# Layer 0 attention: order of the q and k products, and empty products in TensorE's pauses before the first gates

## The chip, the cores and the metric

One core of one Trainium2 chip runs the kernel in a single launch. The metric is the device time in microseconds, the median of several executions. Beside the plain runs there is one profiled execution, whose trace gives the starts and durations used below. TensorE is called PE in the rows, VectorE DVE, ScalarE ACT, GpSimd POOL and SyncE SP.

## What is computed

The reference is a block of two layers on `x` (4 batches, 256 tokens, 256 features) with a context of 4 x 256 x 128. Each layer adds a gated cross attention and then a gated mixture of experts:

```python
x = x + tanh(g_xattn[0]) * L0_xattn(layernorm(x), ctx, Wq, bq, Wk, bk)
x = x + tanh(g_ffn[0])   * L0_ffn(layernorm(x), ...)     # 8 experts, top 2, and a shared one
x = x + tanh(g_xattn[1]) * L1_xattn(layernorm(x), ctx, ...)   # 16 heads
x = x + tanh(g_ffn[1])   * L1_ffn(layernorm(x), ...)     # 64 experts, top 6, and a shared one

def L0_xattn(logits, features, Wq, bq, Wk, bk):
    query, key = features @ Wq.T + bq, features @ Wk.T + bk
    energy = query @ key.T                       # per batch, 256 x 256
    return logits @ softmax(energy).T
```

The change lies in layer 0's attention and in the stretch up to the gates of its experts.

## The kernel before

The code is written engine by engine, each engine's instructions in a fixed order, with semaphores between the engines. An instruction that waits holds everything behind it on its engine. Nothing is moved by a scheduler.

Layer 0's attention goes as follows. SP loads half of `x`, then the weights, the transposed context `ctxT_sb` (128 features by 1024 tokens), the other half of `x`, the gains and all else. TensorE projects q and k: four products of 128x512 (L1206), q of tokens 0 to 511, q of 512 to 1023, then k likewise, into banks 0 to 3. ACT adds the bias as it takes each bank to `qT0` or `kT0` (L591); it has first waited for the gains and taken their tanh (`tg`, L572). After the fourth it makes a rounded copy of the context for layer 1, `ctxh` (L580), and POOL then computes the rest, `ctxl` (L446). `energy(b)` (L1213) makes the scores of batch b in bank b % 2. For each batch DVE takes the row maxima (`max0`, L818 and L820), ACT the exponentials (`exp0`, L600), DVE normalizes (`norm0`, L825 and L827), TensorE transposes (`att_turn`, L1223), ACT copies to `attT` (`att_evac`, L608), TensorE multiplies with the transposed, normalized `x` (`attend`, L1233), and DVE adds the result to `X` (`x1`, L834). `ln_turn(k, half)` (L1191) transposes the k-th normalized `x` into banks 4 to 7, and `xt_evac` on ACT and DVE (L576, L804) copies it to `XT`.

The second layer norm and the experts follow: `ln_turn(1, 0)`, the eight products of `gates0(0)` (L1291, 8 columns each), `up0(0, 0, 0)` (the first half of the shared expert's first product, twelve products of 128x512 on lines L1258 to L1260, here as `XBh`, `XBl`, `w13h`, `w13l`), `ln_turn(1, 1)`, `gates0(1)`, `up0(0, 0, 1)`. ACT rounds `XT` to `XBh`; DVE (first half, L859) and POOL (second half, L470) compute the rest, `XBl`. On POOL the reciprocal roots of the second layer norm (`rstd`, L438) stand behind two splits of the shared expert's weights (`w13l`, `w2l`, L452 and L458), and these behind ACT's copies `w13h` and `w2h`, which stand behind the last `att_evac`.

`clear(target)` (L1201) is a product of one row of zeros with 512 zeros in bf16, written over a whole bank. Before, it stands only ahead of the expert loop, four times.

Of the kernel before, what the change touches and what calls it, by code (L numbers as in the profile page):

```python
# [22 lines left out]
ACT = mybir.ActivationFunctionType  # L23
# [8 lines left out]
C = 128  # L32
# [16 lines left out]
AUX = 16  # L49
ROW = D + AUX  # L50
PAST = 8.0 * T
W_PARTS = 48


# [19 lines left out]
def flamingo(nc, x, ctxT, mask, g_xattn, g_ffn, wqk0, bqk0, gate0T, w13_0, w2_0,  # L74
# [12 lines left out]
    with ExitStack() as ctx:  # L87
        place = {}

        def sb(name, shape, dt=F32):  # L90
            place[name] = -(-nc.sbuf_base // 32) * 32
            return ctx.enter_context(nc.sbuf_tensor(name, shape, dt))

        def sem(name):
            return ctx.enter_context(nc.semaphore(name))

        bank = [ctx.enter_context(nc.psum_tensor(f"bank{i}", [P, 512], F32)) for i in range(8)]
# [15 lines left out]
        ctxT_sb = sb("ctxT_sb", [C, T])  # L113

        wqk_sb = sb("wqk_sb", [C, 2 * C])
# [68 lines left out]
        count = sb("count", [1, E1])  # L184
# [21 lines left out]
        def over(name, shape, host, skip=0):  # L206
# [24 lines left out]
        s_zero = sem("s_zero")  # L231
# [8 lines left out]
        s_qk, s_qke, s_en, s_nm0, s_e0, s_att, s_tA, s_atev, s_xm, s_x1 = (sem(n) for n in (  # L240
            "s_qk", "s_qke", "s_en", "s_nm0", "s_e0", "s_att", "s_tA", "s_atev", "s_xm", "s_x1"))
# [153 lines left out]
        def _(pool):  # L395
# [32 lines left out]
            pool.memset(pad_aux[:, 0:AUX - 1], -1.0).then_inc(s_const, 1)  # L428
            pool.memset(pad_aux[:, AUX - 1:AUX], PAST).then_inc(s_const, 1)
            pool.memset(aux[:, :, 14:AUX], 0.0).then_inc(s_const, 1)  # L430
# [139 lines left out]
        def _(act):  # L570
# [14 lines left out]
                copy(raw(woh, u), raw(wo_sb, u), s_woh)  # L585


            for i in range(4):
                act.wait_ge(s_qk, i + 1)
                dst = (qT0, kT0)[i // 2]  # L590
                act.activation(dst[:, (i % 2) * 512:(i % 2) * 512 + 512], bank[i][:, :], ACT.Identity,  # L591
                               bias=bqk_sb[:, i // 2:i // 2 + 1]).then_inc(s_qke, 1)
            copy(ctxh[:, :], ctxT_sb[:, :], s_ch)

# [588 lines left out]
        def _(pe):  # L1183
            mm, turn = pe.matmul, pe.transpose

            def ln_turn(k, half, base=4):
                for jj in range(4):
                    j = half * 4 + jj
                    pe.wait_ge(s_xn, NT * k + j + 1)
                    for c in range(KD):  # L1190
                        last = turn(bank[base + 2 * c + half][:, jj * P:(jj + 1) * P], XN[:, j, c * P:(c + 1) * P], ident[:, :])  # L1191
                last.then_inc(s_lt, 1)

            def xt_wait(k, half):
                pe.wait_ge(s_xtA, 2 * k + half + 1)
                pe.wait_ge(s_xtV, 2 * k + half + 1)
# [3 lines left out]
            def clear(target):  # L1200
                mm(target, zero16[0:1, 0:P], zero16[0:1, 0:512], start=True, stop=True)  # L1201


            pe.wait_ge(s_ctx, 48)
            for i in range(4):
                mm(bank[i][:, :], wqk_sb[:, (i // 2) * C:(i // 2 + 1) * C], ctxT_sb[:, (i % 2) * 512:(i % 2) * 512 + 512],  # L1206
                   start=True, stop=True).then_inc(s_qk, 1)

            def energy(b):
                if b >= 2:  # L1210
                    pe.wait_ge(s_e0, 2 * (b - 2) + 2)
                for c in range(2):
                    last = mm(bank[b % 2][:, c * S:(c + 1) * S], qT0[:, b * S + c * P:b * S + (c + 1) * P],  # L1213
                              kT0[:, b * S:(b + 1) * S], start=True, stop=True)
                last.then_inc(s_en, 1)

            def att_turn(b):
                pe.wait_ge(s_att, 2 * b + 2)
                if b >= 2:
                    pe.wait_ge(s_atev, b - 1)  # L1220
                for n in range(2):
                    for m in range(2):
                        last = turn(bank[2 + b % 2][:, n * S + m * P:n * S + (m + 1) * P],  # L1223
                                    att[:, b % 2, m, n * P:(n + 1) * P], ident[:, :])
                last.then_inc(s_tA, 1)

            def attend(b):
                pe.wait_ge(s_atev, b + 1)
                if b >= 2:
                    pe.wait_ge(s_x1, b - 1)  # L1230
                for c in range(2):
                    for n in range(2):
                        last = mm(bank[4 + b % 2][:, c * S:(c + 1) * S], XT[:, n, b * S + c * P:b * S + (c + 1) * P],  # L1233
                                  attT[:, b % 2, n * S:(n + 1) * S], start=(n == 0), stop=(n == 1))
                last.then_inc(s_xm, 1)

            pe.wait_ge(s_qke, 4)
            energy(0)
            energy(1)
            pe.wait_ge(s_const, 13)  # L1240
            ln_turn(0, 0)
            ln_turn(0, 1)
            att_turn(0)
            energy(2)
            att_turn(1)
            energy(3)
            xt_wait(0, 1)
            attend(0)
            attend(1)
            att_turn(2)  # L1250
            attend(2)
            att_turn(3)
            attend(3)

# [29 lines left out]
            def gates0(half):  # L1286
                xt_wait(1, half)
                pe.wait_ge(s_g0, 16)
                for j in range(4 * half, 4 * half + 4):
                    for c in range(KD):  # L1290
                        last = mm(bank[4][:, j * E0:(j + 1) * E0], XT[:, c, j * P:(j + 1) * P], gate0_sb[:, c, :],  # L1291
                                  start=(c == 0), stop=(c == KD - 1))
                return last

            pe.wait_ge(s_x1, 3)
            ln_turn(1, 0)
            gates0(0)
            pe.wait_ge(s_e0, 2 * B)
            pe.wait_ge(s_xbl, 1)
# [192 lines left out]
            def up1(l, k, u):  # L1492
                t = l * E1 + k * GRING + u
                pe.wait_ge(s_w1[u % RING], (l * (E1 // RING) + k * (GRING // RING) + u // RING + 1) * W_PARTS)
                pe.wait_ge(s_gT, t + 1)
# [98 lines left out]
```

## Time and profile before

| what | value |
|---|---|
| median of 3 runs | 674.51 us (671.68 to 675.33) |
| the profiled execution's own time | 675.12 us |
| its span, from first to last instruction | 673.3 us |
| TensorE products / VectorE / GpSimd / ScalarE busy | 561.1 / 408.4 / 288.7 / 281.4 us |
| mean granted TensorE clock | 0.928 |

The span is what the rows are read in; 1.8 us of the execution's own time lie around it. Busy times are a mean over stages that have different limits. Only the first 65 us concern this change, and there the order of the chain counts, not the busy share. [...] A matmul of f32 is recorded as two instructions.

### The profile page before, as it was taken

The numbers are of one execution on the slowest core, as the hardware profiler recorded it, in microseconds if no ns is written. First come the engines' busy times: TensorE is split into PE (matmuls) and PEld (weight loads), VectorE is DVE, ScalarE is ACT, GpSimd is POOL, SyncE is SP. The second block draws the span as 40 slices with busy tenths as digits, with TensorE's granted clock in tenths as the row PEclk, the third lists the DMA queues.
The fourth block names the chain that finished last, engine by engine and source line by source line (L and its number), as shares of the span: only waits on it lengthen the run. The fifth ranks groups of instructions, "written<-read, shape, count | busy, mean of one in ns | idle before, by whom it ended". The sixth has DMA issues, their size and how long they took to land.

```text
span 673.3 us, 13295 instructions
## 1 busy us (share of the span) xinstructions
PE 561.1 (83%) x3667; PEld 490.5 (73%) x3667; DVE 408.4 (61%) x1443; ACT 281.4 (42%) x741; POOL 288.7 (43%) x351
## 2 busy tenths in 40 slices
PE   5767999947999999999999987846788888887870
PEld 2556888846899999999999986335676677676640
DVE  4647545464788878888788887762344444443445
ACT  3314353315766666766667660202222232222210
POOL 5022555422424242433334321205667777776520
PEclk9977999977999999999999997977899999999985
DMA  8100663000101010010100001113667777776376
GB/s 283 44 1 13 161 127 110 0 0 0 40 2 41 0 39 20 19 39 0 39 0 0 1 2 63 47 44 106 207 189 233 223 231 228 225 236 208 109 232 205
DMA packets 48700, 63.38 MB, mean 94 GB/s; under 512 B 8202, under 2 KB 35917, under 8 KB 48672
## 3 DMA queue, kind: packets, MB, share of 16 engines
q1 hardware_dynamic: 42400, 47.68, 23.8%
q0 software_dynamic: 6272, 15.35, 7.1%
q8 instruction: 14, 0.23, 0.1%
q14 instruction: 14, 0.11, 0.1%
HBM read 54.24 MB, written 10.85 MB: 97 GB/s over the span
## 4 chain that ended last, share of the span: by engine, by line
PE 56%; DVE 14%; DMA 13%; issue 11%; POOL 3%; ACT 1%; SPq 1%; POOLq 0%; DVEq 0%; ACTq 0%
PE bank L1258 14%; PE bank L1260 12%; PE bank L1259 12%; DMA Sb<-rows_d,idx_now 5%; DMA G<-rows_d,idx_now 4%; PE bank L1355 4%; PE bank L1507 4%; PE bank L1331 2%; DMA work<-y_d 2%; PE bank L1498 2%; DVE work L1175 2%; PE bank L1489 2%; PE bank L1450 1%; POOL y_d L549 1%; DVE yw L1104 1%
## 5 line engine op out<-in xcount | busy, mean ns | idle before, releaser
L500 POOL TENSOR_SCALAR Pr<-Pr,rs,flag 128x256 f32<-128x256 f32 x128 | 69.8, 555 | 121.6 <-DVE rs L954 121.6
L1104 DVE TENSOR_SCALAR yw<-bank,gate_of 128x256 f32<-128x256 f32 x64 | 30.9, 484 | 90.5 <-PE bank L1507 90.5
L549 POOL DMA_INDIRECT y_d<-yw,dest x64 | 65.3, 1020 | 34.0 <-issue 18.1
L1498 PE MATMUL bank<-gT,w_sb 128*88 128x128 f32 x512 | 69.8, 281 | 0.9 <-ACT gT L758 0.9
L1498 PEld LDWEIGHTS bank<-gT,w_sb 128*88 128x88 f32 x512 | 64.8, 163 | 7.5 <-ACT gT L758 2.0
L1507 PE MATMUL bank<-w_sb,hT 88*128 88x256 f32 x256 | 68.1, 389 | 0.8 <-DVE yw L1104 0.8
L688 ACT ACTIVATE Pr<-Sm,nmx 128x256 f32<-128x256 f32 x128 | 64.3, 506 | 10.6 <-DVE nmx L949 7.4
L762 ACT ACTIVATE hT<-bank 88x256 f32<-88x256 f32 x64 | 24.3, 379 | 91.4 <-PE bank L1498 80.5
L580 ACT ACTIVATE PrTh<-bank 128x512 fp32r<-128x512 f32 x64 | 39.2, 613 | 39.6 <-PE bank L1355 39.6
L946 DVE CUSTOM_DVE_ANT_0 Sm<-bank,maskb 128x256 f32<-128x256 f32 x128 | 49.2, 422 | 9.2 <-PE bank L1260 7.7
L1507 PEld LDWEIGHTS bank<-w_sb,hT 88*128 88x128 f32 x256 | 44.5, 194 | 5.2 <-issue 1.2
L928 DVE TENSOR_TENSOR OTl<-bank,OTh 128x256 fp32r<-128x256 f32 x64 | 26.5, 414 | 34.6 <-ACT OTh L580 34.6
L758 ACT ACTIVATE gT<-bank 128x256 f32<-128x256 f32 x64 | 24.5, 382 | 48.0 <-PE bank L1489 47.4
L541 POOL DMA_INDIRECT G<-rows_d,idx_now x32 | 31.3, 978 | 29.7 <-DVE idx_now L1082 18.6
L928 DVE TENSOR_TENSOR PrTl<-bank,PrTh 128x512 fp32r<-128x512 f32 x64 | 43.7, 683 | 0.2 <-ACT PrTh L580 0.2
L1258 PE MATMUL bank<-Kh,Qh 128*128 128x256 f32 x128 | 39.4, 308 | 4.7 <-DVE nmx L949 2.1
L1355 PE MATMUL bank<-ident,Pr 128*128 128x128 f32 x256 | 38.9, 275 | 2.0 <-POOL Pr L500 1.9
L464 POOL TENSOR_TENSOR hbl<-work,hbh 128x512 fp32r<-128x512 f32 x18 | 23.2, 1291 | 39.0 <-ACT hbh L580 39.0
L1258 PE MATMUL bank<-XTh,wqh 128*128 128x256 f32 x128 | 39.4, 308 | 0.0
L1258 PE MATMUL bank<-PrTh,Vh 128*128 128x256 f32 x128 | 38.8, 303 | 0.0
L1258 PE MATMUL bank<-woh,OTh 128*128 (+1 forms) x128 | 36.3, 284 | 2.1 <-DVE OTl L928 1.3
L580 ACT ACTIVATE OTh<-bank 128x256 fp32r<-128x256 f32 x64 | 24.2, 378 | 30.4 <-PE bank L1260 30.2
(229 smaller groups left out, 1695.5 us busy)
## 6 DMA issues: line engine op xcount, KB each, us to landing
w_sb<-in_w SPq DMA_DIRECT2D x64, 176.0 KB
w_sb<-in_w SPq DMA_DIRECT2D x64, 160.0 KB
work<-y_d SPq DMA_DIRECT2D x24, 256.0 KB, 4.4
Sb<-score_d SPq DMA_DIRECT2D x8, 512.0 KB, 10.2
wqkv_sb<-in_wqkv SPq DMA_DIRECT2D x8, 384.0 KB, 3.0
w_sb<-in_w SPq DMA_DIRECT2D x9, 256.0 KB, 6.8
wo_sb<-in_wo SPq DMA_DIRECT2D x8, 256.0 KB, 3.0
w_sb<-in_w SPq DMA_DIRECT2D x9, 128.0 KB, 6.1
```

The lines of the kernel that those rows point to most:

```text
L500: pool.tensor_scalar(Pr[:, p, c, :], Pr[:, p, c, :], rs1[:, p, c:c + 1], flag[:, b:b + 1], ALU.mult, ALU.mult).then_inc(s_P, 1)
L549: pool.indirect_dma_start(y_d, bass.IndirectOffsetOnAxis(ap=dest[u % RING][:, 0:1], axis=0), yw[u % RING][:, :], None, bounds_check=K1 * T ...
L580: act.activation(dst, src, ACT.Copy).then_inc(sem, 1)
L688: act.activation(Pr[:, p, c, :], Sm[:, p, c, :], ACT.Exp, bias=nmx1[:, p, c:c + 1], scale=SCALE, accum_out=sm1[:, p, c:c + 1]).then_inc(s_ ...
L928: dve.tensor_tensor(dst, src, hi, ALU.subtract).then_inc(sem, 1)
L946: tally.mark(dve.tensor_tensor_reduce(Sm[:, p, c, :], bank[p][:, c * S:(c + 1) * S], maskb[:, b, :], 1.0, -3e38, ALU.add, ALU.max, mx1[:, ...
L1258: mm(dst, ah, bh, start=start, stop=False, **more)
L1259: mm(dst, ah, bl, start=False, stop=False, **more)
L1260: return mm(dst, al, bh, start=False, stop=stop, **more)
L1355: last = turn(bank[2][:, sc * S + tc * P:sc * S + (tc + 1) * P], Pr[:, hh, tc, sc * P:(sc + 1) * P], ident[:, :])
L1498: last = mm(bank[2 + u % 2][0:IH, i * CAP:(i + 1) * CAP], w1_sb[:, u % RING, c, i * IH:(i + 1) * IH], gT[:, u % 2, c * CAP:(c + 1) * CAP], ...
L1507: last = mm(bank[6 + u % 2][:, 0:D], hT[:, u % 2, c * CAP:(c + 1) * CAP], w2e_sb[:, u % RING, c, :], start=(c == 0), stop=(c == 1))
```

## The change

In the new kernel the four projections go to banks 2, 4, 3 and 5 (`QK_BANK`), and TensorE makes q of the first 512 tokens, k of the first 512 and q of the second 512; then come `energy(0)` and `energy(1)`, which wait only for the first two to have been taken to `qT0` and `kT0`; then k of the second 512. ACT takes the banks in the same order. `ln_turn(0, ...)`, which writes banks 4 to 7, waits for all four. `fill(count, target)` issues `clear` that many times into one bank that holds nothing needed: 14 ahead of the projections (after a wait for `zeros`), 4 after `ln_turn(0, 1)`, 3 before `att_turn(2)`, 5 before `attend(2)`, 5 before `att_turn(3)`, 3 before `attend(3)`, 8 after it, and 7 between `ln_turn(1, 0)` and `gates0(0)`: 49 in all.

```diff
+QK_BANK = (2, 4, 3, 5)
...
-            for i in range(4):
-                act.wait_ge(s_qk, i + 1)
+            for n, i in enumerate((0, 2, 1, 3)):
+                act.wait_ge(s_qk, n + 1)
                 dst = (qT0, kT0)[i // 2]
-                act.activation(dst[:, (i % 2) * 512:(i % 2) * 512 + 512], bank[i][:, :], ACT.Identity,
+                act.activation(dst[:, (i % 2) * 512:(i % 2) * 512 + 512], bank[QK_BANK[i]][:, :], ACT.Identity,
...
+            def fill(count, target):
+
+                for _ in range(count):
+                    clear(bank[target][:, :])
+
+            pe.wait_ge(s_zero, 1)
+            fill(14, 7)
             pe.wait_ge(s_ctx, 48)
-            for i in range(4):
-                mm(bank[i][:, :], wqk_sb[:, (i // 2) * C:(i // 2 + 1) * C], ctxT_sb[:, (i % 2) * 512:(i % 2) * 512 + 512],
+            def project_qk(i):
+                mm(bank[QK_BANK[i]][:, :], wqk_sb[:, (i // 2) * C:(i // 2 + 1) * C], ctxT_sb[:, (i % 2) * 512:(i % 2) * 512 + 512],
                    start=True, stop=True).then_inc(s_qk, 1)
+
+            for i in (0, 2, 1):
+                project_qk(i)
 
             def energy(b):
                 if b >= 2:
                     pe.wait_ge(s_e0, 2 * (b - 2) + 2)
+                pe.wait_ge(s_qke, 2 if b < 2 else 4)
...
-            pe.wait_ge(s_qke, 4)
             energy(0)
             energy(1)
+            project_qk(3)
             pe.wait_ge(s_const, 13)
+            pe.wait_ge(s_qke, 4)
             ln_turn(0, 0)
             ln_turn(0, 1)
+            fill(4, 3)
             att_turn(0)
...
             attend(1)
+            fill(3, 7)
             att_turn(2)
+            fill(5, 7)
             attend(2)
+            fill(5, 7)
             att_turn(3)
+            fill(3, 7)
             attend(3)
+            fill(8, 7)
...
             ln_turn(1, 0)
+            fill(7, 7)
             gates0(0)
```

At the start of TensorE's program there stood, in the kernel before (the context is `ctxT_sb`, q and k lie in `work`, `s_ctx` counts the loads and `s_qke` the banks taken by ACT):

```order
L1206 MATMUL bank<-ctxT_sb,wqk_sb 128x512 [waits s_ctx]
L1206 MATMUL bank<-ctxT_sb,wqk_sb 128x512 x3
L1213 MATMUL bank<-work 128x256 [waits s_qke]
L1213 MATMUL bank<-work 128x256 x3
L1191 MATMUL bank<-ident,XN 128x128 [waits s_xn,s_const]
```

and in the changed kernel, whose line numbers are higher by 1 to 12 here, there stands on TensorE at the same place:

```order
L1202 MATMUL bank<-zeros 128x512 [waits s_zero]
L1202 MATMUL bank<-zeros 128x512 x13
L1214 MATMUL bank<-ctxT_sb,wqk_sb 128x512 [waits s_ctx]
L1214 MATMUL bank<-ctxT_sb,wqk_sb 128x512 x2
L1225 MATMUL bank<-work 128x256 [waits s_qke]
L1225 MATMUL bank<-work 128x256
L1225 MATMUL bank<-work 128x256 [waits s_qke]
L1225 MATMUL bank<-work 128x256
L1214 MATMUL bank<-ctxT_sb,wqk_sb 128x512
L1192 MATMUL bank<-ident,XN 128x128 [waits s_xn,s_qke,s_const]
```

The scores of the first two batches moved ahead of the last projection, and the wait for all four banks moved to the first transposes of `XN`.

From the third batch of the attention to the first gates, TensorE's rows before were these (`ident,att` is `att_turn`, `attT,XT` is `attend`, `gate_sb,XT` is `gates0`):

```order
L1223 MATMUL bank<-ident,att 128x128 x4
L1233 MATMUL bank<-attT,XT 128x256 x4
L1223 MATMUL bank<-ident,att 128x128 x4
L1233 MATMUL bank<-attT,XT 128x256 x4
L1191 MATMUL bank<-ident,XN 128x128 x8
L1291 MATMUL bank<-gate_sb,XT 128x8 x8
```

and in the changed kernel TensorE has there:

```order
L1202 MATMUL bank<-zeros 128x512 x3
L1235 MATMUL bank<-ident,att 128x128 x4
L1202 MATMUL bank<-zeros 128x512 x5
L1245 MATMUL bank<-attT,XT 128x256 x4
L1202 MATMUL bank<-zeros 128x512 x5
L1235 MATMUL bank<-ident,att 128x128 x4
L1202 MATMUL bank<-zeros 128x512 x3
L1245 MATMUL bank<-attT,XT 128x256 x4
L1202 MATMUL bank<-zeros 128x512 x8
L1192 MATMUL bank<-ident,XN 128x128 x8
L1202 MATMUL bank<-zeros 128x512 x7
L1310 MATMUL bank<-gate_sb,XT 128x8 x8
```

Nothing changed places there; empty products stand between all of the steps, the second five of them directly behind `attend(2)` and ahead of `att_turn(3)`.

## Rows read from the trace of the kernel before

**Rows 1.** The page, part 2: granted TensorE clock in 40 slices of 16.8 us, in tenths.

```profile
PEclk9977999977999999999999997977899999999985
```

**Rows 2.** Timeline of PE, 7 to 24 us: start us, us, engine, line, operation.

```profile
7.63 6.61 PE L1206 MATMUL bank<-ctxT_sb,wqk_sb 128*128 128x512 f32 x8 [7.63 <-DMA ctxT_sb<-in_ctxT]
15.01 1.99 PE L1213 MATMUL bank<-work 128*128 128x256 f32 x8 [0.78 <-ACT work L591]
...
21.12 0.66 PE L1223 MATMUL bank<-ident,att 128*128 128x128 f32 x4 [2.37 <-DVE att L827]
...
23.78 3.62 PE L1233 MATMUL bank<-attT,XT 128*128 128x256 f32 x16
```

**Rows 3.** Timeline of ACT, 10 to 19 us.

```profile
10.00 0.20 ACT L572 ACTIVATE tg<-gains 128x4 f32<-128x4 f32 x1 [7.98 <-DMA gains<-in_g_ffn]
10.11 0.67 ACT L591 ACTIVATE work<-bank,bqk_sb 128x512 f32<-128x512 f32 x1
...
14.86 1.05 ACT L580 ACTIVATE ctxh<-ctxT_sb 128x1024 fp32r<-128x1024 f32 x1
```

**Rows 4.** Timeline of DVE, 10 to 46 us.

```profile
10.96 2.84 DVE L799 TENSOR_SCALAR XN<-X,moments,rstd 128x256 f32<-128x256 f32 x8
16.18 0.69 DVE L818 TENSOR_REDUCE mx<-bank 128x2 f32<-128x512 f32 x1 [2.39 <-PE bank L1213]
16.91 1.45 DVE L820 TENSOR_SCALAR nmx<-mx 128x2 f32<-128x2 f32 x1
...
18.98 0.17 DVE L820 TENSOR_SCALAR nmx<-mx 128x2 f32<-128x2 f32 x1
19.06 1.28 DVE L804 COPY XT<-bank 128x512 f32<-128x512 f32 x2
...
20.45 0.61 DVE L827 TENSOR_SCALAR att<-att,rs 128x256 f32<-128x256 f32 x2
...
44.65 1.22 DVE L859 TENSOR_TENSOR XBl<-XT,XBh 128x1024 fp32r<-128x1024 f32 x1
```

**Rows 5.** Timeline of POOL, 0 to 19 us.

```profile
0.74 0.52 POOL L396 MEMSET zeros<- 128x512 f32 x1 [0.29 <-POOLq L1584]
...
15.99 2.35 POOL L446 TENSOR_TENSOR ctxl<-ctxT_sb,ctxh 128x1024 fp32r<-128x1024 f32 x1 [1.45 <-ACT ctxh L580]
```

**Rows 6.** Timeline of PE, 30 to 71 us.

```profile
30.36 3.60 PE L1233 MATMUL bank<-attT,XT 128*128 128x256 f32 x8 [1.68 <-ACT attT L608]
...
35.16 1.99 PE L1233 MATMUL bank<-attT,XT 128*128 128x256 f32 x8 [0.69 <-ACT attT L608]
39.34 1.31 PE L1191 MATMUL bank<-ident,XN 128*128 128x128 f32 x8 [2.19 <-DVE XN L799]
42.92 3.55 PE L1291 MATMUL bank<-gate_sb,XT 128*128 128x8 f32 x16 [2.27 <-issue]
46.33 0.77 PE L1258 MATMUL bank<-XBh,w13h 128*128 128x512 f32 x1
...
51.36 1.03 PE L1191 MATMUL bank<-ident,XN 128*128 128x128 f32 x8
53.22 2.42 PE L1291 MATMUL bank<-gate_sb,XT 128*128 128x8 f32 x16 [0.83 <-ACT XT L576]
...
62.47 1.02 PE L1201 MATMUL bank<-zeros 1*128 1x512 bf16 x4 [0.47 <-DVE S0T L885]
...
70.31 0.39 PE L1258 MATMUL bank<-XBh,w13h 128*128 128x512 f32 x1
...
70.54 0.40 PE L1259 MATMUL bank<-XBl,w13h 128*128 128x512 f32 x1
```

**Rows 7.** Busy time by stretch: PE, PEld, DVE, ACT, POOL (count), clock, DMA share, GB/s.

```profile
32.00:34.00 2.00, 2.00 (x7) 1.48 (x6) 0.00 (x0) 0.00 (x0) 0.00 (x0) 0.50 0.00 0
...
54.00:56.00 2.00, 1.65 (x11) 1.55 (x10) 2.00 (x4) 0.57 (x3) 1.65 (x1) 0.62 0.00 0
...
64.00:66.00 2.00, 1.56 (x4) 1.29 (x5) 1.83 (x4) 1.23 (x2) 0.78 (x1) 0.68 0.12 33
```

## The prediction

> **What bounds the kernel now.** I read the page first, for the granted clock by slices: it stands at 0.9 or more except in four places, and the first of these, two slices at 0.7 from 33 to 67 us, is where this change works [rows 1]. Then I read the timeline of each engine from 7 to 71 us, because here the engines take turns, and last the clock of single stretches. A reader should see three things.
>
> First, the page shows the full clock from the start, but the products say otherwise: four projections of 512 columns take 6.61 us, 1.65 each, while four score products of 256 columns take 1.99 with their drain, about 0.43 each [rows 2]. [...] By the page's 1.00 alone, the 14 products ahead of the projections could gain nothing.
>
> Second, ACT starts its first bias at 10.11, since it waits for the gains until 10.00 [rows 3], and DVE normalizes `X` until 13.80 before it can look at a score [rows 4]. These two stand ready to take over when the projections become shorter.
>
> Third, `attend(2)` takes 3.60 us at a clock of 0.50, where two of the same took 3.62 together [rows 2, 6, 7]. The gates take 3.55 us and the first expert product 5.03 (46.33 to 51.36); twelve products at 0.23 (the step from 70.31 to 70.54, in a slice at 0.9) would be 2.76 [rows 1, 6].
>
> **A: the start.** The 14 empty products wait for `zeros`, ready at 1.26 [rows 5]. At half the clock one costs 0.43 (twice the step of about 0.215 that four in 1.02 us with their drain give [rows 6]), so they end by 7.3, before the context at 7.63 [rows 2]: they cost nothing, and the projections should run at 0.85. Then I follow the new order. ACT takes the first two banks from 10.11 at some 0.63 each, to 11.4. Both score pairs run from 11.45 to 13.2 (4 x 0.43), the fourth projection to 14.05. ACT takes it by 14.75 and then copies `ctxh` for 1.05 [rows 3], to 15.8. Only then come the exponentials: the fourth projection, now last, still holds ACT. DVE does the two maxima between 13.8 and 15.5, ahead of POOL's `ctxl`, which now starts at about 15.85 and takes 2.35, to 18.2 [rows 4, 5]. TensorE's 16 transposes wait for the fourth bank and run from 14.8 to 16.7 (twice 1.03 less the drain [rows 6]); DVE's copies of `XT` end at 17.4, and the normalizing of batch 0 is wanted at 17.6.
>
> Before, a small DVE operation that met `ctxl` took 1.45 instead of 0.17 and ended with it, at 18.36 against 18.34 [rows 4, 5]. So normalizing should wait to 18.2 and end at 18.85; `att_turn(0)` starts at 18.9 instead of 21.12 [rows 2]. **A is -2.2.** If that wait is not met it is -2.8; if the fourth projection runs at half the clock and ACT's steps slip, -1.4. [...] The four empty products behind the transposes (0.9) lie within the remaining wait for the normalizing (16.7 to 18.9).
>
> **B: the third and fourth batch.** Up to `attend(1)` everything follows 2.2 earlier. The 3 and 5 products before `attend(2)` cost 0.65 and 1.1 and lie in waits; `attend(2)` itself waited 1.68 for `attT` [rows 6]. At the full clock it takes 1.81 instead of 3.60: -1.8. But before, `att_turn(3)` followed without a wait; now five empty products stand in front of it, 1.1 us on the path. **B is -0.7.** It passes on whole, because `attT`, `w13h`, POOL's splits and its reciprocal root, and `XN` follow `att_turn(3)` one by one. Behind it the 3 products (0.65) stand in a wait of 0.69, the 8 (1.75) in one of 2.19, the 7 (1.5) in one of 2.27 [rows 6]: nothing, as long as the clock is full.
>
> **C: gates and first expert product.** At the full clock the gates take at most 2.42, the time of the second set, whose end was already slow [rows 6, 7]. They end at 45.3 in the old times; the expert product waits for `XBl`, 44.65 + 1.22 = 45.87 [rows 4], so it starts 0.4 earlier. It takes 2.76 to 5.03, so C lies between -0.4 and -2.7. No empty product stands between the gates and it. In the second set the clock fell (0.62 in 54 to 56 [rows 7]) after eight transposes and gates. Here seven empty products stand between transposes and gates, so the fall should come later or not at all, but I can't place it. **I take -1.5, the middle.** `ln_turn(1, 1)` stands behind it on TensorE, and ACT's and POOL's work on the second half of `XBl` follow that, so C passes on whole. What comes then, the second gates and expert product, has no empty products: zero.
>
> DMA is not touched: no transfer moves, and SP's queue has none that waits for these steps before the router's scores.
>
> **Sum.** -2.2 - 0.7 - 1.5 = -4.4. The execution with the trace took 675.12 (673.3 of span and 1.8 around it), so 670.7; it lies 0.6 above the median of the runs, 674.51, so **670.1 us**, 0.65% less.
>
> **Rivals.**
> 1. *The clock stays full through the first expert product.* -2.8 - 0.7 - 2.7 = -6.2, 668.3. For it: busy TensorE from 35 us on. Against it: gates and transposes alone did not hold the clock in the second set.
> 2. *The start and the gates give little.* -1.4 - 0.7 - 0.4 = -2.5, 672.0, within 0.5%. For it: ACT and DVE are each next in line by less than a microsecond at several points; the clock falls in the gates.
> 3. *Empty products do not hold the clock: slower.* Each has one row of 128. The only place that has such products is 62.47, and soon behind it the clock fell (0.68 in 64 to 66 [rows 6, 7]), though there was a pause too. Then `attend(2)` stays at 3.60 and the five behind it cost 2.15; three cost 1.3 in a wait of 0.69, so +0.6; `attend(3)` goes from 1.99 to 3.6, +1.6; eight cost 3.45 in 2.19, +1.3; seven cost 3.0 in 2.27, +0.75. Sum +6.4, less 2.2 of the start: +4.2, 678.7. It decides from where `attend(2)` still runs at 0.50; with the clock full in part of the stretch, it is some 676.
>
> The three runs of before spread over 3.65 us, so part of the slow stretches may be shorter in other runs than in this trace; that moves each of these sums by about 1 us and has no chance of its own.
>
> **Chances.** Forecast 0.45, rival 1 0.15, rival 2 0.22, rival 3 0.18. The range reaches from rival 1 with a little under it, 667.8, to beyond rival 2, 674.0; it leaves out most of rival 3 and a small part below. Faster by over 0.5% (under 671.1, about what a measurement of this kernel can tell from no change): rival 1, and most of the forecast, 0.53. Within 0.5%: rival 2, the rest of the forecast and the mildest of rival 3, 0.32. Slower: 0.15.
>
> **What would show it.** A: projections of 0.85, `att_turn(0)` at about 18.9, a normalizing step of batch 0 that ends with `ctxl`. B: `attend(2)` in 1.8 at a clock of 1.00, `att_turn(3)` 2.9 earlier than before. C: the gates in about 2.4, the clock's fall near them, `ln_turn(1, 1)` 4.4 earlier. After 60 us a constant shift. I am wrong if `attend(2)` still takes 3.6, if the empty products delay what waits behind them, or if the shift is lost before the expert loop.

## The result, and the profile after the change

The changed kernel takes 679.44 us (median of 20 runs, 671.17 to 687.63), the kernel before, beside it on the same chip, 672.09 (20 runs). The ratio is 1.007 [1.0045, 1.0095], some 4.7 us (3.0 to 6.4) slower. Disturbed executions are left out of the ratio, so that it isn't the quotient of the two medians, and both profiles of this kernel, the one below with a span of 680.3 us and a second one among the experiments, are of such executions, so that mainly their first 70 us are read.

The page, part 2, granted clock of the changed kernel in 40 slices of 17 us, in tenths; it answers to [rows 1]:

```profile
PEclk9868999988999999999999997977778999999995
```

The low stretch is still there, and it is as deep as before: 0.8, 0.6 and 0.8 in slices two to four, where before had 0.9, 0.7 and 0.7. Now the timeline of PE (start us, us, engine, line, operation; the idle time before it and its releaser in brackets). It answers to [rows 2, 6]; L1202 is the empty product, L1214 a projection, L1235 `att_turn`, L1245 `attend`, L1192 `ln_turn`, L1310 the gates:

```profile
1.32 6.15 PE L1202 MATMUL bank<-zeros 1*128 1x512 bf16 x14 [1.32 <-POOL zeros L397]
7.57 5.49 PE L1214 MATMUL bank<-ctxT_sb,wqk_sb 128*128 128x512 f32 x6
...
20.36 0.66 PE L1235 MATMUL bank<-ident,att 128*128 128x128 f32 x4 [0.85 <-DVE att L828]
...
29.60 3.15 PE L1245 MATMUL bank<-attT,XT 128*128 128x256 f32 x8 [0.44 <-ACT attT L609]
32.67 2.31 PE L1202 MATMUL bank<-zeros 1*128 1x512 bf16 x5
34.91 1.11 PE L1235 MATMUL bank<-ident,att 128*128 128x128 f32 x4
35.96 1.46 PE L1202 MATMUL bank<-zeros 1*128 1x512 bf16 x3
37.35 3.55 PE L1245 MATMUL bank<-attT,XT 128*128 128x256 f32 x8
40.83 1.90 PE L1202 MATMUL bank<-zeros 1*128 1x512 bf16 x8
42.65 1.10 PE L1192 MATMUL bank<-ident,XN 128*128 128x128 f32 x8
43.68 2.95 PE L1202 MATMUL bank<-zeros 1*128 1x512 bf16 x7
46.56 3.58 PE L1310 MATMUL bank<-gate_sb,XT 128*128 128x8 f32 x16
```

Three things are to be seen. The 14 empty products end in time, at 7.47, but the three projections behind them (six records) still take 5.49 us, not the 2.6 of three times 0.85. `attend(2)` still takes 3.15 us, although eight empty products stand before it (three of them ahead of `att_turn(2)`). And the waits that `attend(3)`, `ln_turn(1, 0)` and the gates had in [rows 6] are gone: the empty products have filled them and run over. The stretches of [rows 7], now (us, busy time of PE, PEld, DVE, ACT, POOL with counts, clock, DMA share, GB/s):

```profile
2.00:6.00 4.00, 4.00 (x11) 1.33 (x10) 1.73 (x8) 0.03 (x1) 3.27 (x15) 1.00 0.99 276
30.00:32.00 2.00, 2.00 (x7) 1.63 (x6) 0.62 (x6) 0.00 (x0) 0.00 (x0) 0.57 0.00 0
32.00:34.00 2.00, 2.00 (x6) 0.51 (x6) 1.19 (x3) 0.00 (x0) 0.00 (x0) 0.50 0.00 0
34.00:36.00 2.00, 2.00 (x8) 0.83 (x7) 0.32 (x1) 0.00 (x0) 0.00 (x0) 0.50 0.00 0
```

From 30 to 36 us TensorE is busy without a pause, in the records, and the clock is granted at 0.57 and 0.50. So the busy column doesn't tell the clock. The row from 2 to 6 us carries the trap of the page again: a clock of 1.00, while 14 empty products took 6.15 us, 0.44 each, where five from 27.90 took 1.25 us, 0.25 each, at the same 1.00. So the pace of the products decides.

The table shows where the time went, as starts in the PE timelines of both kernels (us). What a step added is the growth of the difference since the row above.

| start of | before | after | difference | this step added |
|---|---|---|---|---|
| `att_turn(0)` | 21.12 | 20.36 | -0.76 | -0.76 |
| `att_turn(3)` | 33.76 | 34.91 | +1.15 | +1.91 |
| `attend(3)` | 35.16 | 37.35 | +2.19 | +1.04 |
| `ln_turn(1, 0)` | 39.34 | 42.65 | +3.31 | +1.12 |
| `gates0(0)` | 42.92 | 46.56 | +3.64 | +0.33 |
| `ln_turn(1, 1)` | 51.36 | 54.78 | +3.42 | -0.22 |
| first product of the expert loop | 64.44 | 67.38 | +2.94 | -0.48 |
| first down product of layer 1's experts | 459.2 | 462.1 | +2.9 | 0 |

What is lost up to 67 us stays lost, unchanged, for 400 us. The engines that stood ready to take over at the start did what the prediction said of them; DVE's normalizing of batch 0 and POOL's `ctxl`, answering to [rows 4, 5]:

```profile
19.38 0.92 DVE L828 TENSOR_SCALAR att<-att,rs 128x256 f32<-128x256 f32 x2
```

```profile
17.54 2.35 POOL L447 TENSOR_TENSOR ctxl<-ctxT_sb,ctxh 128x1024 fp32r<-128x1024 f32 x1 [2.89 <-ACT ctxh L581]
```

`ctxl` runs to 19.89, the normalizing meets it, takes 0.92 instead of 0.61 and ends at 20.30, 0.41 behind it. But `ctxl` ends 1.7 us later than forecast and `att_turn(0)` starts 1.5 later, because the projections were not faster.

### The profile page after: what moved, and what is told of

It is laid out like the page before. It is cut to its first block, busy times and chain, and to the rows that moved or that the text cites. A ratio compares the mean times of both kernels' runs of the same rounds, so it can differ in the third digit from the quotient of the medians.

```text
span 680.3 us, 13395 instructions
## 1 busy us (share of the span) xinstructions
PE 580.0 (85%) x3716; PEld 497.6 (73%) x3716; DVE 408.3 (60%) x1443; ACT 280.8 (41%) x741; POOL 288.9 (42%) x351
## 4 chain that ended last, share of the span: by engine, by line
PE 59%; DVE 13%; DMA 12%; issue 10%; POOL 3%; ACT 1%; SPq 1%; DVEq 0%; POOLq 0%; ACTq 0%
PE bank L1277 14%; PE bank L1278 12%; PE bank L1279 12%; DMA Sb<-rows_d,idx_now 5%; PE bank L1527 5%; DMA G<-rows_d,idx_now 4%; PE bank L1375 3%; PE bank L1518 3%; PE bank L1351 2%; PE bank L1509 2%; DMA work<-y_d 2%; DVE work L1176 2%; PE bank L1470 1%; DVE yw L1105 1%; DVE Sm L947 1%
## 5 line engine op out<-in xcount | busy, mean ns | idle before, releaser
L1518 PEld LDWEIGHTS bank<-gT,w_sb 128*88 128x88 f32 x512 | 66.6, 167 | 9.4 <-issue 2.0
L1518 PE MATMUL bank<-gT,w_sb 128*88 128x128 f32 x512 | 71.6, 286 | 1.9 <-DMA w_sb<-in_w 1.0
L1527 PE MATMUL bank<-w_sb,hT 88*128 88x256 f32 x256 | 71.4, 404 | 0.8 <-DVE yw L1105 0.8
L1527 PEld LDWEIGHTS bank<-w_sb,hT 88*128 88x128 f32 x256 | 46.7, 203 | 5.6 <-issue 1.2
```

Source lines behind the costliest of these rows:

```text
L1518: last = mm(bank[2 + u % 2][0:IH, i * CAP:(i + 1) * CAP], w1_sb[:, u % RING, c, i * IH:(i + 1) * IH], gT[:, u % 2, c * CAP:(c + 1) * CAP], ...
L1527: last = mm(bank[6 + u % 2][:, 0:D], hT[:, u % 2, c * CAP:(c + 1) * CAP], w2e_sb[:, u % RING, c, :], start=(c == 0), stop=(c == 1))
```

## The experiments

Two theories stood against each other. **Rows** (theory R in the expectations): an empty product raises or holds the clock only if it contracts many rows; those of one row (`zero16[0:1, ...]`) do no more for it than a pause, and cost half-clock time where they lie on the path. **Places**: the empty products do hold the clock as they are, but stand where they lie on the path, or the new order of the projections costs something. The table has the PE timelines' starts, one profile each, and the ratio to the kernel before with its 95% interval.

| kernel | `att_turn(0)` | `attend(2)` takes | `att_turn(3)` | gates | `ln_turn(1, 1)` | expert loop | ratio |
|---|---|---|---|---|---|---|---|
| before | 21.12 | 3.60 | 33.76 | 42.92 | 51.36 | 64.44 | 1 |
| changed | 20.36 | 3.15 | 34.91 | 46.56 | 54.78 | 67.38 | 1.007 [1.0045, 1.0095] |
| changed, again | 19.63 | 3.68 | 33.66 | 46.46 | 54.14 | 66.73 | 1.005 [1.0007, 1.0093] |
| 128 rows | 18.68 | 1.99 | 30.83 | 39.89 | 47.37 | 59.96 | 0.9925 [0.9891, 0.9959] |
| order only | 19.63 | 1.99 | 30.71 | 39.75 | 48.42 | 61.85 | 0.9988 [0.9953, 1.0023] |
| one-row products only | 21.18 | 3.68 | 35.21 | 48.04 | 55.69 | 68.28 | 1.0048 [1.0009, 1.0086] |
| 128 rows, five fewer | 18.75 | 1.99 | 29.82 | 38.88 | 44.81 | 57.41 | 0.9898 [0.9849, 0.9947] |
| 128 rows, five moved, more | 18.61 | 1.99 | 29.68 | 38.74 | 46.06 | 58.40 | 0.9895 [0.9858, 0.9932] |
| start only, 128 rows | 18.89 | 2.00 | 29.95 | 39.00 | 47.34 | 59.94 | 0.9936 [0.9895, 0.9977] |
| 32 rows | 20.49 | 3.65 | 34.50 | 43.62 | 51.37 | 63.96 | 0.9996 [0.9956, 1.0036] |
| 64 rows | 19.79 | 2.00 | 32.14 | 41.25 | 49.50 | 62.69 | 0.9969 [0.9921, 1.0017] |
| 128 rows, one column | 18.63 | 1.99 | 30.97 | 40.08 | 47.55 | 60.69 | 0.9997 [0.9954, 1.004] |

**1. 128 rows instead of one.** All else, the count, the places and the zeros, is as in the changed kernel.

```diff
             def fill(count, target):
 
                 for _ in range(count):
-                    clear(bank[target][:, :])
+                    mm(bank[target][:, :], zero16[0:128, 0:P], zero16[0:128, 0:512], start=True, stop=True)
```

> The changed kernel, but every one of the 49 empty products contracts 128 rows of zeros instead of one. [...] Theory Z (products of zeros never hold the clock, whatever their height): as the changed kernel, ratio about 1.007, projections 1.71 us. Theory G (TensorE's granted clock fell for another reason, such as the long wait before the launch): no change either.

It takes 669.65 us beside 673.53 of before, 0.9925 [0.9891, 0.9959], where Rows had 0.991 to 0.996, with projections of 0.85 us each. PE's timeline and two stretches:

```profile
1.32 5.42 PE L1208 MATMUL bank<-zeros 128*128 128x512 bf16 x14 [1.32 <-POOL zeros L397]
7.54 2.84 PE L1214 MATMUL bank<-ctxT_sb,wqk_sb 128*128 128x512 f32 x6 [0.80 <-DMA ctxT_sb<-in_ctxT]
...
27.92 1.99 PE L1245 MATMUL bank<-attT,XT 128*128 128x256 f32 x8 [0.61 <-ACT attT L609]
29.75 1.24 PE L1208 MATMUL bank<-zeros 128*128 128x512 bf16 x5
30.83 0.60 PE L1235 MATMUL bank<-ident,att 128*128 128x128 f32 x4
...
39.89 1.92 PE L1310 MATMUL bank<-gate_sb,XT 128*128 128x8 f32 x16 [0.76 <-issue]
42.94 0.47 PE L1277 MATMUL bank<-XBh,w13h 128*128 128x512 f32 x1 [1.13 <-issue]
```

```profile
30.00:32.00 2.00, 2.00 (x12) 1.02 (x10) 1.46 (x3) 0.54 (x2) 0.00 (x0) 1.00 0.00 0
42.00:44.00 2.00, 1.06 (x4) 0.84 (x5) 0.84 (x1) 0.00 (x0) 0.00 (x0) 0.85 0.00 0
44.00:46.00 2.00, 2.00 (x6) 1.61 (x5) 0.00 (x0) 0.00 (x0) 0.00 (x0) 0.50 0.00 0
```

The 14 empty products take 5.42 us instead of 6.15, so the clock rose while they ran. The same three projections take 2.84 instead of 5.49, `attend(2)` 1.99 instead of 3.15, the clock from 30 to 32 is 1.00 where it was 0.57, with the busy column at 2.00 in both kernels. Gates and `ln_turn` wait again, so the empty products ahead of them lie in waits once more. The operands are zeros in both kernels, so it isn't the zeros. Count and places being the same, the rows made this difference to the changed kernel; what they do at `attend(2)` beside no empty product at all is another question, which kernels 2 and 8 answer.

**2. The new order without empty products**, and **3. the one-row products in the old order.** In 2 the body of `fill` is emptied; in 3 the kernel before gets `fill` and its eight calls, 49 products, at the places of the changed kernel:

```diff
-                for _ in range(count):
-                    clear(bank[target][:, :])
+                pass
```

```diff
+            pe.wait_ge(s_zero, 1)
+            fill(14, 7)
             pe.wait_ge(s_ctx, 48)
             for i in range(4):
...
             attend(1)
+            fill(3, 7)
             att_turn(2)
+            fill(5, 7)
             attend(2)
+            fill(5, 7)
             att_turn(3)
...
```

> The changed kernel without its 49 empty products: only the new order of the projections and the new waits. Both R and Z: the projections at 1.7 us as before, the start gains 0.5 to 2 us up to att_turn(0), attend(2) at half the clock as before; ratio to before 0.997 to 1.000. A theory that the new order itself costs (the fourth projection now last, ctxh later): ratio 1.003 or more and att_turn(0) later than 21.1 us.

> The kernel before with the 49 empty products of one row at the same places, but with the old order of the projections. R and Z: all of the loss comes from the empty products, so ratio to before 1.007 to 1.012, att_turn(3) 1 to 3 us later than before, gates0(0) 3 to 5 us later. If the loss comes from the order, this run is near 1.000.

Order only: 673.7 us, 0.9988 [0.9953, 1.0023]; one-row products only: 678.37, 1.0048 [1.0009, 1.0086], where more had been expected. PE's timelines, first order only, then one-row products only:

```profile
28.88 1.99 PE L1244 MATMUL bank<-attT,XT 128*128 128x256 f32 x8 [1.69 <-ACT attT L609]
```

```profile
30.42 3.68 PE L1240 MATMUL bank<-attT,XT 128*128 128x256 f32 x8 [0.44 <-ACT attT L608]
...
44.95 3.16 PE L1201 MATMUL bank<-zeros 1*128 1x512 bf16 x7
48.04 3.58 PE L1304 MATMUL bank<-gate_sb,XT 128*128 128x8 f32 x16
```

So the slowdown belongs to the one-row products: with them alone the gates start 5.1 us later than before and the expert loop 3.8. The order by itself brings `att_turn(0)` 1.5 us forward. One expectation missed: with no empty product at all, `attend(2)` was to run at half the clock, and it runs at full clock behind a wait of 1.69, the very wait (1.68) after which it ran at half before [rows 6].

**4. 128 rows without the five on the path.** Against kernel 1:

```diff
             attend(2)
-            fill(5, 7)
             att_turn(3)
```

> As e1_rows128, but without the five empty products between attend(2) and att_turn(3), which TensorE reaches without a wait there. R: another 1.1 us less than e1_rows128 (att_turn(3) directly behind attend(2)), as long as the clock stays full; ratio to before 0.989 to 0.995. Z: 2.2 us less than the changed kernel, ratio about 1.004.

668.33 us, 0.9898 [0.9849, 0.9947], the price of the five being plain:

```profile
27.98 1.99 PE L1245 MATMUL bank<-attT,XT 128*128 128x256 f32 x8 [0.60 <-ACT attT L609]
29.82 0.60 PE L1235 MATMUL bank<-ident,att 128*128 128x128 f32 x4
...
38.88 1.92 PE L1309 MATMUL bank<-gate_sb,XT 128*128 128x8 f32 x16 [0.75 <-issue]
41.93 0.47 PE L1276 MATMUL bank<-XBh,w13h 128*128 128x512 f32 x1 [1.13 <-issue]
...
44.81 1.03 PE L1192 MATMUL bank<-ident,XN 128*128 128x128 f32 x8
```

From `attend(2)` to `att_turn(3)` it is 1.84 instead of 2.91, and the 1.0 reaches the gates unchanged (38.88 against 39.89). From gates to `ln_turn(1, 1)` it is 5.93, where kernel 1 needed 7.48 and before 8.44: here the first expert product took 2.88 (41.93 to 44.81) at a granted clock of 1.00 from 42 to 46, so the clock held through it, while in kernel 1 the clock fell soon after its start (0.85, then 0.50 in the rows above). The edit changed nothing there, so it is not shown that these 1.5 us belong to it.

**5 and 6. 32 rows and 64 rows.** `zero16[0:32, ...]` and `zero16[0:64, ...]` in `fill`:

```diff
-                    clear(bank[target][:, :])
+                    mm(bank[target][:, :], zero16[0:32, 0:P], zero16[0:32, 0:512], start=True, stop=True)
```

> The changed kernel with empty products of 32 rows instead of one. If what holds the clock grows in step with the rows (theory R1), a quarter of the height is still too little: first full clock after 10 us, projections at 1.7 us, attend(2) above 3 us. If any product that fills a whole 32-row strip of the array counts like a full one (theory R2), this behaves as e1_rows128: projections at 0.85, attend(2) at 1.8 to 2.0, first full clock before 8 us.

> The changed kernel with empty products of 64 rows. R1: between the two, so that the clock may rise during the 14 at the start or only later, and the five between attend(2) and att_turn(3) may or may not hold it. R2: as e1_rows128.

672.71 us, 0.9996 [0.9956, 1.0036], and 672.72 us, 0.9969 [0.9921, 1.0017]. PE's timeline with 32 rows, then with 64:

```profile
8.38 4.94 PE L1214 MATMUL bank<-ctxT_sb,wqk_sb 128*128 128x512 f32 x6 [0.92 <-DMA ctxT_sb<-in_ctxT]
...
29.73 3.65 PE L1245 MATMUL bank<-attT,XT 128*128 128x256 f32 x8 [0.45 <-ACT attT L609]
...
35.84 1.99 PE L1245 MATMUL bank<-attT,XT 128*128 128x256 f32 x8
```

```profile
7.78 4.86 PE L1214 MATMUL bank<-ctxT_sb,wqk_sb 128*128 128x512 f32 x6 [0.30 <-DMA ctxT_sb<-in_ctxT]
...
29.03 2.00 PE L1245 MATMUL bank<-attT,XT 128*128 128x256 f32 x8 [0.44 <-ACT attT L609]
```

32 rows behave like one ahead of the projections (4.94) and at `attend(2)` (3.65). Behind that the granted clock was 1.00 from 34 to 42 us, nearly up to the gates at 43.62, `attend(3)` taking 1.99 where one row had 3.55, and the expert loop starts at 63.96 instead of 67.38; whether the rows or the execution did that, one trace can't tell. 64 rows don't raise the clock ahead of the projections (4.86); `attend(2)` is full behind them (2.00), but it was so in kernel 2 without any, so that they hold the clock is not shown.

**7. 128 rows, five moved, and more.** Kernel 4 with five products between gates and first expert product, more around the second gates, and eight of 128 rows in place of the four one-row products ahead of the expert loop. The wait for the last `att_evac` (`s_atev`) moves ahead of the three, which write bank 3:

```diff
             gates0(0)
             pe.wait_ge(s_e0, 2 * B)
+            fill(5, 7)
...
             ln_turn(1, 1)
+            pe.wait_ge(s_atev, B)
+            fill(3, 3)
             gates0(1).then_inc(s_lg0, 1)
-            pe.wait_ge(s_atev, B)
+            fill(7, 3)
...
-                clear(bank[4 + q][:, :])
+                fill(2, 4 + q)
```

> As e4_rows128_less5, with empty products of 128 rows also in the later pauses: 5 between gates0(0) and up0(0, 0, 0), 3 between ln_turn(1, 1) and gates0(1), 7 before up0(0, 0, 1), and 8 instead of 4 clearing products of 128 rows before the expert loop. [...]

668.24 us, 0.9895 [0.9858, 0.9932], where 1.5 to 3 us less than kernel 4 were expected if the rows are what counts: it is no faster than kernel 4. PE's timeline, and then DMA issues on SP's queue, of this kernel and of kernel 4 (line 308 loads the router's scores):

```profile
41.74 0.79 PE L1276 MATMUL bank<-XBh,w13h 128*128 128x512 f32 x1
...
51.45 0.50 PE L1276 MATMUL bank<-XBh,w13h 128*128 128x512 f32 x1
...
70.40 0.50 PE L1276 MATMUL bank<-XBh,w13h 128*128 128x512 f32 x1 [3.29 <-DVE work L900]
```

```profile
56.32 0.52 SPq L330 DMA_DIRECT2D score_d<-S0T  x1
59.72 9.55 SPq L308 DMA_DIRECT2D Sb<-score_d  x4
```

```profile
55.33 0.53 SPq L330 DMA_DIRECT2D score_d<-S0T  x1
57.17 9.13 SPq L308 DMA_DIRECT2D Sb<-score_d  x4
```

The twelve products from 51.45 run at full pace, 0.23 from start to start at a granted clock of 1.00, and so do those of the loop's first, from 58.40, while those of the first expert product, from 41.74, began at 0.43 (clock 0.50 up to 44) in spite of the five ahead of them, and `ln_turn(1, 1)` is 1.2 us later than in kernel 4. But soon after, at 70.40, TensorE waits 3.29 us for DVE, and DVE waits 7.2 us for the scores, whose four loads take 9.55 us from 59.72. In this trace they are the next bound. They were issued 3.40 us after the score write here, and 1.84 in kernel 4, because SP waits in the program for that write to land (`s_S0d`), and it landed 3.4 us after its issue here, 1.8 in kernel 4. Why the write took longer stays open.

**8. The new order with the first 14 products alone**, of 128 rows; the other seven calls of `fill` are deleted.

```diff
             fill(14, 7)
...
             ln_turn(0, 1)
-            fill(4, 3)
             att_turn(0)
...
-            fill(3, 7)
             att_turn(2)
-            fill(5, 7)
             attend(2)
-            fill(5, 7)
             att_turn(3)
...
```

> The new order with the 14 products of 128 rows ahead of the projections and no other empty product. It prices the start alone (term A of the prediction, -2.2 us): att_turn(0) at 18.7 to 19.0 us instead of 21.1; behind that the clock falls as in the kernel before, attend(2) and the first expert product at half the clock as there. Ratio to before 0.995 to 0.999, between e2_order_only and e1_rows128.

670.86 us, 0.9936 [0.9895, 0.9977], where 0.995 to 0.999 were expected.

```profile
18.89 0.66 PE L1235 MATMUL bank<-ident,att 128*128 128x128 f32 x4 [1.81 <-DVE att L828]
...
28.12 2.00 PE L1245 MATMUL bank<-attT,XT 128*128 128x256 f32 x8 [1.68 <-ACT attT L609]
```

The start gives its 2.2 us alone, and `attend(2)`, expected at half the clock, is full again behind a wait of 1.68. The expert loop starts at 59.94, as in kernel 1 (59.96): in these two executions the 35 later products of 128 rows brought nothing, five of them being on the path.

**9. The changed kernel once more**, for a second profile, and **10. products of 128 rows and one column of weights.**

```diff
-                    clear(bank[target][:, :])
+                    mm(bank[target][0:1, :], zero16[:, 0:1], zero16[:, 0:512], start=True, stop=True)
```

> The changed kernel as it is, on the chip of the last experiment and with another profile. Theory R (one row does not count for the clock): ratio to before 1.004 to 1.010 again, projections at 1.7 us, the first full clock after 10 us, the empty products behind attend(2) at 0.43 each whenever the clock is down there. If the loss of the first comparison was an accident of that profile, ratio 0.998 to 1.002.

> The changed kernel with empty products that contract 128 rows but have one column of weights instead of 128 (the output is one row of the bank). If rows alone count, as e1_rows128: first full clock before 8 us, projections at 0.85. If rows times columns count, as with one row: first full clock after 10 us, projections at 1.7, and a time of about 1.007 of before.

The changed kernel: 678.21 us, 1.005 [1.0007, 1.0093]; with one column: 670.59, 0.9997 [0.9954, 1.004]. PE's timelines in this order:

```profile
7.40 5.08 PE L1214 MATMUL bank<-ctxT_sb,wqk_sb 128*128 128x512 f32 x6
...
28.87 3.68 PE L1245 MATMUL bank<-attT,XT 128*128 128x256 f32 x8 [0.45 <-ACT attT L609]
32.48 1.25 PE L1202 MATMUL bank<-zeros 1*128 1x512 bf16 x5
...
37.94 3.59 PE L1202 MATMUL bank<-zeros 1*128 1x512 bf16 x8
```

```profile
1.32 5.69 PE L1208 MATMUL bank<-zeros 128*1 128x512 bf16 x14 [1.32 <-POOL zeros L397]
8.08 2.84 PE L1214 MATMUL bank<-ctxT_sb,wqk_sb 128*128 128x512 f32 x6 [1.07 <-DMA ctxT_sb<-in_ctxT]
...
27.88 1.99 PE L1245 MATMUL bank<-attT,XT 128*128 128x256 f32 x8 [0.47 <-ACT attT L609]
```

The changed kernel's slow projections and its slow `attend(2)` repeat, and the gates start at 46.46 again. In between the loss lies elsewhere: the five behind `attend(2)` take 1.25 here, at a granted clock of 1.00, and the eight 3.59, at 0.50, where the first profile had 2.31 and 1.90. So the shares of single steps in the table of the first profile hold for that execution, the sum up to the gates for both. One column of weights is enough, if 128 rows are contracted: projections at 2.84 and `attend(2)` at 1.99, as in kernel 1. Its total, though, shows no gain over before, while layer 1's experts begin at 455.2 in its trace, in kernel 1's at 455.0 and in that of before at 459.2. What comes after that point, some 172 us, scatters more than this change is worth: 170.1 to 177.4 from first to last of one group of its products in the ten profiles of the other kernels. So I go by the early milestones more than by the totals.

What stays open: the trace has +2.9 us at 459 us, the ratio +4.7 (3.0 to 6.4). No profile here shows where the rest arises.

## Why the prediction was wrong

**The step that failed** is the sentence on A's cost: "they cost nothing, and the projections should run at 0.85". The first half holds (they end at 7.47, the context comes at 7.57). The second half does not: the projections ran at 1.7 each, and kernel 1, by the rows alone, gives the 0.85. In all five kernels with 128 rows ahead of them they ran at that pace (2.78 to 2.84 for three), in none of the four kernels with 1, 32 or 64 (4.86 to 5.49 for three, 6.49 for the four of kernel 3). The unspoken premise, that any product raises the clock and holds it, one of a single row too, carries B and C as well ("nothing, as long as the clock is full"). No run shows it: with one row three projections took 5.49 and 5.08 us in the two profiles. The text had the objection in its hand: rival 3 begins "Each has one row of 128", and the only row on such products, 62.47, was followed by a fall. I set it aside with "though there was a pause too", and gave it 0.18. No row of the trace spoke for the forecast's own premise.

**A.** Forecast -2.2; changed kernel -0.8 and -1.5 in two profiles; kernel 8 -2.2, kernel 1 -2.4. The chain that I followed (ACT's gains at 10.0, the fourth projection holding ACT, `ctxl` holding the normalizing) is the one in the traces of kernels 1 and 8, where the projections run at full clock: the normalizing takes 0.93 and 0.92 us there and ends 0.41 behind `ctxl` in both, as -2.2 rather than -2.8 had it. In kernel 2 the order alone brought 1.5 of the 2.2, without empty products.

**B.** Forecast -0.7, and nothing from there to the gates; measured +1.9 from `att_turn(0)` to `att_turn(3)` and +2.5 from there to the gates, mostly at half clock (+1.4 and +3.6 in the second profile). The five on the path were priced rightly at 1.1 for full clock (kernel 1 against 4: 1.0); at half they took 2.31. The -1.8 for `attend(2)` was mis-sized for another reason too: it was read from one execution of before, and kernels 2 and 8 have the full clock there after the same wait. What empty products gain at that place differs between executions, while on the path the five cost 1.07 us even at full clock (kernel 1 against 4).

**C.** Forecast -1.5, between -0.4 and -2.7. With 128 rows, from the gates to `ln_turn(1, 1)`, it was -1.0 (kernel 1) and -2.5 (kernel 4), both inside; so the middle was a guess about where the clock falls, as the text says. In the changed kernel gates and first expert product together gave -0.2. What comes behind, put at zero, gave -0.5 in it and in kernels 1 and 4.

**The rival that came true** is the third. It priced +4.2 us, and the trace has +2.9 at the expert loop. Its terms: `attend(2)` and the five +1.9 (forecast +2.15); three +1.0 (+0.6); `attend(3)` and eight together +1.1 (+2.9), since the clock was full again while the eight ran (1.90 us, not 3.45); seven +0.3 (+0.75); the start only -0.8 (-2.2). The rival kept the -2.2 of the start, which needs the premise that it denies; that its sum still comes near the measured +4.7 is partly luck. "After 60 us a constant shift" held, +2.94 at the loop and +2.9 at 459 us. The time, 679.44, lies outside the range, on the far side from the forecast.

## What to carry to other kernels

Give an empty product that is to raise TensorE's clock all 128 rows to contract: here 14 of those brought three projections to 2.78 to 2.84 us, with 128 columns of weights and with one, while 14 of a single row left them at 5.49 and 5.08 and took 6.15 us themselves. Whether it works is read from the pace of the next product of known size, not from the busy share (2.00 of 2 us from 30 to 32 at a clock of 0.57 in the changed kernel and of 1.00 in kernel 1), nor from the granted clock of the first microseconds (1.00 from 2 to 6 us while one empty product took 0.44). Put such products only where the engine waits anyway: behind `attend(2)`, which `att_turn(3)` followed at once, five cost 1.07 us at full clock and took 2.31 at half. And take what a slow stretch is worth from more than one execution.

## What the runs showed of the hardware

- It is the contracted rows that made the difference to the clock, read from the pace: 14 products of 1 or 32 rows, busy from 1.32 to 7.47 us, left the projections behind them at about 1.7 us each (4.94 to 5.49 for three, 6.49 for the four of kernel 3); of 128 rows they brought them to about 0.85 (2.78 to 2.84 for three), also with one column of weights. In kernel 7 the 14 of 128 rows took 6.15 us themselves, 5.42 in kernel 1: there the clock rose only as they ended, so that fewer, by my estimate from these two times, might not have done. 64 rows did not raise it (4.86 for three). With no empty product it was 4.48 (the trace of kernel 2).
- An empty product of 512 columns took the same time at one clock with 1, 32, 64 and 128 rows: 14 of them took 6.15 us with 1, 32 and 64 rows and, in kernel 7, with 128, and five at full clock 1.24 or 1.25 with 1, 32, 64 or 128.
- The same wait of 1.7 us ahead of `attend(2)` was followed by half the clock in one kernel's trace (3.60 us) and by the full clock in two others' (1.99, 2.00). With empty products of 1 or 32 rows in that wait it was slow in all four traces (3.15 to 3.68), with 128 rows full in all four (1.99). The changed kernel's two profiles differ as well, with 5.49 and 5.08 us for the same three projections.
